# Counting edges two source blocks at a time, routers in column groups, zero matmuls around the ranks

### What is the reference?

```python
# L0: attention is masked by which edges exist
adj = jnp.zeros((N, N), dtype=bool).at[edge_index[0], edge_index[1]].set(True)
scores = jnp.where(adj[None], scores, NEG)
has_edge = adj.any(axis=1)
# L1, L2, L3: sums over the edges of a node; SAGE's is a mean
aggr = jax.ops.segment_sum(h[src], dst, num_segments=n) * inv_deg
# L0 and L3: a router picks experts
logits = flat @ router_w.T
topk_vals, topk_idx = jax.lax.top_k(logits, K)
```

### What does the change do?

*Counting.* The source one-hot is 256 columns wide: `low` is the source modulo 256, and its one is `scale`, 1 for the lower half of sources and 4096 for the upper. A product then holds two counts, as digits to base 4096, and a tile needs two products in place of four. A digit pair must fit into an fp32 sum, so the 68 tiles are cut into three groups of 23, which use banks 4, 5 and 6, 7 in turn; ScalarE reads a group out while the next one runs (`read_group`), scaled by 1/4096 and shifted. VectorE takes the digits apart (`counted`) by adding and subtracting a large number that rounds, and sums the groups.

*Routers.* The gate weights are padded with zeros to 32 columns (`pad`), and each feature block's product goes to PSUM partitions of its own, 32 apart. The four partial sums are added by the turn, which is now a matmul against `pile`, four stacked 8 x 8 identities.

*Zeros.* `RoutedFfn.tensor` issues nine zero matmuls ahead of the wait for `chosen` and seven behind the ranks.

```diff
+GATE = P // T
+HALF = N // 2
+DIGIT = 4096.0
+MIDDLE = 1472.0 / DIGIT
+ROUND = 1.5 * 2.0 ** 23
...
+    GROUPS = 3
+    GROUP = -(-ET // GROUPS)
...
+        self.digits = [sb(c, k, "digits", [P, 2, N]) for _ in range(self.GROUPS)]
+        self.high, self.more = [sb(c, k, n, [P, 2, N]) for n in ("high", "more")]
+        self.middle = sb(c, k, "middle", [P, 1])
+
+    def read_group(self, a, g):
+
+        bank = T + 2 * (g % 2)
+        for h in range(2):
+            m = a.activation(self.digits[g][:, h, :], self.k.ps[:, bank + h, :], ACT.Identity,
+                             bias=self.middle[:, 0:1], scale=1.0 / DIGIT)
+            if g == self.GROUPS - 1:
+                m.then_inc(self.copied.sem, 1)
+        if g < self.GROUPS - 1:
+            m.then_inc(self.read.sem, 1)
...
-            oh_s, oh_d = [[sb(c, k, n, [P, N], BF16) for _ in range(self.AHEAD)] for n in ("oh_s", "oh_d")]
+            oh_s, oh_d = [[sb(c, k, n, [P, w], BF16) for _ in range(self.AHEAD)] for n, w in (("oh_s", HALF), ("oh_d", N))]
+            upper, low, scale = [sb(c, k, n, [P, ET]) for n in ("upper", "low", "scale")]
...
+                    v.tensor_reduce(k.pile[:], k.ident[:].rearrange("p (j w) -> p w j", w=GATE)[:, 0:EXPERTS, :],
+                                    AX.X, ALU.add)
                     v.tensor_copy(k.onesb[:], k.ones[:])
                     v.tensor_copy(k.beforeb[:], k.before[:])
+                    v.memset(self.middle[:], -MIDDLE)
+                    ch.link(v.tensor_scalar(upper[:], k.drawn_src[:], float(HALF), None, ALU.is_ge))
+                    v.scalar_tensor_tensor(low[:], upper[:], -float(HALF), k.drawn_src[:], ALU.mult, ALU.add)
+                    v.tensor_scalar(scale[:], upper[:], DIGIT - 1.0, 1.0, ALU.mult, ALU.add)
...
-                        v.tensor_scalar(oh_s[u][:], k.ramp[:], k.drawn_src[:, i:i + 1], None, ALU.is_equal)
+                        v.tensor_scalar(oh_s[u][:], k.ramp[:, 0:HALF], low[:, i:i + 1], scale[:, i:i + 1],
+                                        ALU.is_equal, ALU.mult)
...
+                    for g in range(self.GROUPS - 1):
+                        a.wait_ge(self.grouped.sem, self.grouped.at(g + 1))
+                        self.read_group(a, g)
...
-                        for t in range(T):
-                            pe.matmul(k.ps[:, T + t, :], oh_s[u][:, t * P:(t + 1) * P], oh_d[u][:],
-                                      start=(i == 0), stop=(i == ET - 1))
+                        g, first = i // self.GROUP, i % self.GROUP == 0
+                        last = i == ET - 1 or (i + 1) % self.GROUP == 0
+                        if first and g >= 2:
+                            pe.wait_ge(self.read.sem, self.read.at(g - 1))
+                        for h in range(2):
+                            m = pe.matmul(k.ps[:, T + 2 * (g % 2) + h, :], oh_s[u][:, h * P:(h + 1) * P], oh_d[u][:],
+                                          start=first, stop=last)
+                        if last and g < self.GROUPS - 1:
+                            m.then_inc(self.grouped.sem, 1)
...
-        for t in range(T):
-            a.activation(k.C[:, t, :], k.ps[:, T + t, :], ACT.Copy).then_inc(self.copied.sem, 1)
+        self.read_group(a, self.GROUPS - 1)
...
+    def counted(self, v, ch):
+
+        k, high, more, rest = self.k, self.high, self.more, self.digits[0]
+        for g in range(self.GROUPS):
+            if g == self.GROUPS - 1:
+                v.wait_ge(self.copied.sem, self.copied.at(2))
+            digit, to = self.digits[g], more if g else high
+            ch.link(v.tensor_scalar(to[:], digit[:], ROUND, ROUND, ALU.add, ALU.subtract))
+            ch.link(v.tensor_tensor(digit[:], digit[:], to[:], ALU.subtract))
+            if g:
+                ch.link(v.tensor_tensor(rest[:], rest[:], digit[:], ALU.add))
+                ch.link(v.tensor_tensor(k.C[:, 2:4, :] if g == self.GROUPS - 1 else high[:], high[:], more[:], ALU.add))
+        ch.link(v.tensor_scalar(k.C[:, 0:2, :], rest[:], self.GROUPS * MIDDLE, DIGIT, ALU.add, ALU.mult))
...
-        v.wait_ge(self.copied.sem, self.copied.at(T))
-        for t in range(T):
-            v.tensor_scalar(k.no_edge[:, t, :], k.C[:, t, :].bitcast(F32), 0.0, -NEG, ALU.is_equal, ALU.mult)
+        self.counted(v, ch)
+        v.tensor_scalar(k.no_edge[:], k.C[:].bitcast(F32), 0.0, -NEG, ALU.is_equal, ALU.mult)
...
-        self.g = sb(c, k, "gate", [P, T, width])
+        self.g = sb(c, k, "gate", [P, T, GATE])
...
+    def pad(self, eng):
+
+        eng.memset(self.g[:, :, self.width:GATE], 0.0).then_inc(self.k.gate_padded.sem, 1)
...
-            m = pe.matmul(k.ps[0:width, bank, :], self.g[:, f, :], self.cols[:, f, :], start=(f == 0), stop=(f == T - 1))
+            m = pe.matmul(k.ps[f * GATE:(f + 1) * GATE, bank, :], self.g[:, f, :], self.cols[:, f, :],
+                          start=True, stop=True)
...
-            m = pe.transpose(k.ps[:, bank, t * 8:t * 8 + width], self.logits_at[0:width, t * P:(t + 1) * P],
-                             k.ident[0:width, 0:width])
+            m = pe.matmul(k.ps[:, bank, t * 8:t * 8 + width], self.logits_at[:, t * P:(t + 1) * P],
+                          k.pile[:, 0:width], start=True, stop=True)
...
-        a.activation(self.logits_at[0:self.width, :], k.ps[0:self.width, bank, :], ACT.Copy).then_inc(k.gate_rows.sem, 1)
+        a.activation(self.logits_at[:], k.ps[:, bank, :], ACT.Copy).then_inc(k.gate_rows.sem, 1)
...
+        keep_busy(pe, k, 3, 9)
...
+        keep_busy(pe, k, 3, 7)
...
+        self.r.pad(gp)
```

More of the change, by code:

```diff
@@ L307, in __init__ @@
         self.sums, self.inv = sb(c, k, "sums", [P, T, 8]), sb(c, k, "inv", [P, T])
+        self.grouped, self.read = signals(c, k, "counts_grouped", "counts_read")
+        self.digits = [sb(c, k, "digits", [P, 2, N]) for _ in range(self.GROUPS)]
[10 more added lines that the diff above has]
+            m.then_inc(self.read.sem, 1)
     def run(self, edges, early):
@@ L432, in done @@
     def done(self):
-        done((self.summed, 1), (self.copied, T))
+        done((self.summed, 1), (self.copied, 2), (self.grouped, self.GROUPS - 1), (self.read, self.GROUPS - 1))
 def keep_busy(pe, k, bank, n):
@@ L622, in columns @@
                             pe.wait_ge(counts.summed.sem, counts.summed.at(1))
-                        if counts is not None and bank + t >= T:
+                        if counts is not None and T <= bank + t < T + 2:
                             pe.wait_ge(counts.copied.sem, counts.copied.at(bank + t - T + 1))
@@ L900, in done @@
         k = self.k
-        done((k.gate_loaded, 32 if self.bias is not None else 16), (k.gate_mm, 1), (k.gate_rows, 1), (k.gate_turned, 1), (k.gate_ready, 1), (k.gate_exped, 1))
+        done((k.gate_loaded, 32 if self.bias is not None else 16), (k.gate_padded, 1), (k.gate_mm, 1), (k.gate_rows, 1), (k.gate_turned, 1), (k.gate_ready, 1), (k.gate_exped, 1))
 class RoutedFfn:
@@ L2874, in _ @@
                     weights(sp, e, e % 2)
+            @block.gpsimd
+            def _(gp):
+                r.pad(gp)
             @block.tensor
@@ L3035, in program @@
         k.pos_last = [Ticker(c.enter_context(nc.semaphore(f"position_last{u}"))) for u in range(2)]
-        k.gate_loaded, k.gate_mm, k.gate_rows, k.gate_turned, k.gate_ready, k.gate_exped = [Ticker(c.enter_context(nc.semaphore(n))) for n in (
-            "gate_loaded", "gate_mm", "gate_rows", "gate_turned", "gate_ready", "gate_exped")]
+        k.gate_padded, k.gate_loaded, k.gate_mm, k.gate_rows, k.gate_turned, k.gate_ready, k.gate_exped = [Ticker(c.enter_context(nc.semaphore(n))) for n in (
+            "gate_padded", "gate_loaded", "gate_mm", "gate_rows", "gate_turned", "gate_ready", "gate_exped")]
         k.gain_loaded = Ticker(c.enter_context(nc.semaphore("gain_loaded")))
@@ L3063, in program @@
         k.eps = sb(c, k, "eps", [P, 1])
+        k.pile = sb(c, k, "pile", [P, EXPERTS])
         k.row_st, k.row_mv = sb(c, k, "row_st", [P, T, 6]), sb(c, k, "row_mv", [P, T, 2])
```

3 lines of the change are left out of this document (2 added, 1 removed).

### What does the profiler show before the change?

One profiled execution on the slowest core, in us unless ns is written; L12 is line 12 of the kernel. 1 busy time (PEld: TensorE's weight loads), 2 busy tenths in 40 slices (PEclk: granted clock), 3 DMA queues, 4 the chain that ended last, 5 costly groups with the idle time before them and its releaser, 6 DMA issues. The chain is left out here.

```text
span 2031.8 us, 27351 instructions
## 1 busy us (share of the span) xinstructions
PE 1898.8 (93%) x8967; PEld 1042.6 (51%) x8967; DVE 952.7 (47%) x2888; ACT 499.7 (25%) x1379; POOL 318.8 (16%) x342
## 2 busy tenths in 40 slices
PE   8998997999989999999999799879789999979999
PEld 4454455766735434543453333334434444458876
DVE  7464455100069886998698721156432223240102
ACT  0153352111134361225224412137110000010000
POOL 0000000333407502740471000000000000010001
PEclk9999998999989999999999899989899999989999
DMA  4003008998358603740578199943352220089884
GB/s 165 1 1 104 1 2 333 399 358 328 118 170 268 179 1 129 238 119 1 150 214 284 41 329 386 386 144 127 124 180 80 88 88 0 0 311 403 326 316 157
DMA packets 180666, 358.02 MB, mean 176 GB/s; under 512 B 28816, under 2 KB 38304, under 8 KB 180524
## 3 DMA queue, kind: packets, MB, share of 16 engines
q1 hardware_dynamic: 157548, 285.94, 38.9%
q0 software_dynamic: 22976, 70.23, 11.6%
HBM read 334.43 MB, written 21.69 MB: 175 GB/s over the span
## 5 line engine op out<-in xcount | busy, mean ns | idle before, releaser
L1088 PEld LDWEIGHTS ps<-tokT,w 128*128 128x128 f32 x2304 | 259.8, 192 | 10.7 <-issue 6.7
L1088 PE MATMUL ps<-tokT,w 128*128 128x128 f32 x2304 | 260.6, 275 | 3.1 <-DVE tokT L1233 3.1
L1546 POOL DMA_INDIRECT w<-xl_d,src_i x216 | 213.3, 987 | 293.3 <-DMA xl_d<-XL 225.2
L1642 PE MATMUL ps<-XP,wide 128*128 (+1 forms) x456 | 185.2, 507 | 0.0
L1647 PE MATMUL ps<-w,ident 128*128 128x512 f32 x270 | 140.3, 601 | 8.2 <-DMA w<-xl_d,src_i 7.9
L1642 PEld LDWEIGHTS ps<-XP,wide 128*128 128x128 f32 x456 | 81.6, 189 | 72.6 <-issue 67.3
L1757 ACT ACTIVATE wide<-oht 128x128 fp32r<-128x128 bf16 x228 | 68.1, 308 | 196.9 <-PE ps L1647 176.9
L1311 POOL DMA_INDIRECT spread_d<-N,slot x12 | 11.8, 980 | 664.3 <-DVE slot L1192 661.2
L1107 PE MATMUL ps<-w,O 128*128 128x512 f32 x256 | 111.2, 592 | 0.0
L1919 DVE SCALAR_TENSOR_TENSOR w<-ps,w 128x512 f32<-128x512 f32 x144 | 98.1, 682 | 4.1 <-PE ps L1647 3.7
L1247 DVE TENSOR_TENSOR hT<-act,ps 128x512 f32<-128x512 f32 x20 | 13.8, 688 | 178.5 <-ACT act L1140 178.5
(11 more groups left out here) (518 smaller groups left out, 3051.4 us busy)
## 6 DMA issues: line engine op xcount, KB each, us to landing
w<-L_ffn_W SPq DMA_DIRECT2D x16, 2048.0 KB, 12.8
w<-L_ffn_W SPq DMA_DIRECT2D x8, 4096.0 KB, 17.6
w<-fc1T SPq DMA_DIRECT2D x32, 1024.0 KB, 14.2
w<-fc2T SPq DMA_DIRECT2D x30, 1024.0 KB, 14.2
w<-L_ffn_w_gate SPq DMA_DIRECT2D x20, 1024.0 KB, 9.2
w<-L_ffn_w_up SPq DMA_DIRECT2D x20, 1024.0 KB, 12.1
w<-L_ffn_w_down SPq DMA_DIRECT2D x10, 2048.0 KB, 15.2
w<-L_ffn_w SPq DMA_DIRECT2D x8, 2048.0 KB, 13.2
```

Of the source, the lines that this page charges most:

```text
L1088: m = pe.matmul(k.ps[:, 1 + (q * ins + i) % 4, s * P:(s + 1) * P], self.W1[u][i][:, f, (q * T + s) * P:(q * T + s + 1) * P], self.tokT[:, ...
L1546: gp.indirect_dma_start(self.G[:, u, :], None, k.xl_d, bass.IndirectOffsetOnAxis(ap=k.src_i[:, i:i + 1].bitcast(U32), axis=0)).then_inc(k. ...
L1642: m = pe.matmul(bank, self.wide[:, i % DEEP, :], self.XP[:, q].rearrange("p t n -> p (t n)")[:, bass.ds(at, D)], start=False, stop=(q == 1 ...
```

### How long did it take before?

| | us |
|---|---|
| median of 3 runs | 2035.28 |
| lowest and highest | 2035.04, 2037.95 |
| the profiled execution | 2033.54 |
| its span, first to last instruction | 2031.8 |

### What was expected?

TensorE, busy 93% of the span, was taken as the bound. Loop -24.1, three routers -6.1 and L0 FFN -1.6 make -31.8 us: 2033.54 to 2001.7, plus 1.7 for the median, 2003.5 us; 8-in-10 range 1999 to 2010.

### Faster or slower?

Run time went down by 1.6%.

| | before | after |
|---|---|---|
| median, us | 2035.16 (2032.65 to 2037.95, 4 runs) | 2002.01 (1999.71 to 2004.55, 4 runs) |
| profiled execution, us | 2033.54 | 1999.71 |
| its span, us | 2031.8 | 1998.0 |
| its mean granted clock | 0.974 | 0.978 |

The ratio is 0.9837, with an interval of 0.9818 to 0.9856: 33 us faster. 2003.5 us were predicted, with a range of 1999 to 2010.

A forecast was written before the change was run, and what follows sets the result against it.

The forecast's parts named there:

- The loop, -24.1 us: Counting loop at the start: two wide matmuls fewer per tile, VectorE bounding the middle tiles; it ends at 52.4 us.
- Rival B: Counting loop: the new one-hot form takes 0.39 us, the loop ends 5.8 us later, total 2009.3 us; chance 0.11.
- rival E: Counting loop: TensorE's clock stays at 1.2 GHz, loop ends near 85, total 2036 us or up to 2063; chance 0.03.
- The digits at nothing: Behind the loop: eleven VectorE operations, about 11.5 us, cost nothing under 15.9 us of VectorE idle time.
- The routers, -2.04 us each: Three routers: products in four column groups save 2.54 us, turns as fp32 matmuls add 0.5; -6.1 us together.
- the bound of 1.3: Router turns: upper bound in us for eight instructions by the slow-clock row, 8 x 0.17; 0.9 was taken.
- Rival C: Routers: column groups overlap only in part, five rounds instead of two, +1.3 us each, total 2007.4 us; chance 0.09.
- The estimate of 1.5 us by that figure: Router products by the skill page's 2.38 times: 1.5 us, so the three routers would give 4.8 us.
- L0's zeros, -1.6 us: L0 FFN: if zero matmuls hold the clock, token matmuls take 3.6 instead of 5.3 us.
- rival D: Zeros don't hold the clock, and the last FFN's token wait lowers it again, about 1.7 us; 2008.3 us; chance 0.14.
- The last FFN, -2.04 us: L3 FFN: second granule's token wait grows by what the clock gives, so only the router's 2.04 us come through.
- The sum: Whole kernel: -24.1 - 6.1 - 1.6 = -31.8 us from the profiled 2033.54 us.

The follow-up runs named there:

- second trace: Changed kernel run and profiled once more, nothing altered: 2002.6 us, ratio 0.984. The kernel before also got one: 2038.93 us in one run.
- longer chain: Changed kernel plus nine more VectorE additions on 1024 columns, scratch results only, ahead of the digit operations: 2010.99 us, ratio 0.9895.
- Count only: Only the counting change against the kernel before, with routers as before and no zero matmuls: 2008.2 us, ratio 0.986.
- no-zeros run: Changed kernel without both sets of zero matmuls (nine ahead of the choice, seven behind the ranks): 2003.57 us, ratio 0.9845.
- Fewer zeros: Changed kernel with five zero matmuls ahead of the choice in the last FFN and eight in L0, in place of nine: 2000.94 us, ratio 0.9841.

### Why was the prediction right, and where it was off?

**The loop, -24.1 us: -23.9 measured, and -24.2 in the second trace.** The time that the forecast interpolated, 340 ns for the one-hot with two scalars, was measured at 341 ns. VectorE's first one-hot came at 7.47 for a forecast 6.79 + 0.75 = 7.54, TensorE at 8.14 for 8.2, the tile at 0.53 for 0.54. One term was mis-sized: "for about 3 us TensorE runs at the low level". It ran there from 8.14 to about 13.3, some 5 us. Tile 12 then started at 16.90, not 16.2. VectorE, a little further ahead by then, gave most of it back, and the end is 52.6 for 52.4. Rival B (a slow form) is ruled out by the 341 ns, rival E (a clock that stays low) by the tiles from 13.70 on.

**The digits at nothing: right.** From 67.90 to the end of L468 at 79.6 they take 11.7 us for the 11.5 to 13 forecast. The longer chain shows that cover is the reason and that it was not wide: 6.9 us were left, where the forecast's figures leave 15.9 - 11.7 = 4.2. The forecast counted VectorE's idle time up to its last value addition, but TensorE's first turn waits only for the first one (`valued.at(e + 1)` with `e` = 0). Before, that one ended at 112.82, 8.85 us ahead of the turns at 121.67. With the 9.35 us ahead of the minima that makes 18.2 us of cover. Less 11.7, and with 0.2 that `no_edge` saves as one instruction, 6.7 are left; in the changed kernel's own trace the first addition ends at 91.11 and the turns start at 97.76, 6.65 us later.

**The routers, -2.04 us each: -1.9 by their rows.** Products 1.07 for 1.06 forecast; turns 1.06 in L0 and 0.95 in SAGE for 0.9. Where the router met the low clock the turns took 1.88 us, above the bound of 1.3: that came from the earlier trace rows' 5.31 us for 32, which are part at one level and part at the other. Rival C (groups that overlap in part) fell, since eight products in four groups take 1.07 us where one after another they took 3.60, 3.4 times faster. The Trainium skill, page "TensorE: Matmul & The Clock Gate", section "Measured speedup vs the span model", has 2.38 times for three column tiles and no figure for four. The estimate of 1.5 us by that figure came out too long: with four tiles the trace shows 1.07. SAGE's piece shrank by 3.9 us. It holds the products but not the turns, so 2.54 of them are the router; 1.5 are the norm's turns ahead of it, 3.53 us in the trace of before and 2.03 after, with no line changed. "Count only", with the old router, has the shorter norm's turns too (2.02 us) and took 80.62 there.

**L0's zeros, -1.6 us: right in size.** The token matmuls take 3.73 us for 3.6. The no-zeros run puts the zeros at 1.3 to 2.2 us; its token matmuls took 6.06 us, more than the 5.31 of the earlier trace rows. The half of rival D that said "the zeros don't hold the clock" was half true: the nine zeros ran at the low level for most of 3.79 us, and the ranks started 0.14 us after the choice; it was during them that the clock came back. The seven zeros behind the ranks (1.67 us) and the token matmuls profited.

**The last FFN, -2.04 us: nothing measured.** This step failed. From the first gate product to the second W1 the kernel before took 38.70 us and the changed one takes 38.64. The prediction said that the token wait would grow by what the clock gives and that "only the router's 2.04 us come through". The tokens did come 1.7 us earlier, 29.6 us behind the first gate product for 31.3 before. What took this back is the low clock behind the wait of 2.34 us: 0.51 in the window above, which makes L1166 1.5 us longer and the turns ahead of it 0.2. The zeros also held the tokens up. The nine of them outlast the choice: VectorE has `m` at 1760.14, and the ranks start at 1761.38, 1.2 us late, because the last FFN's choice is shorter than L0's (from the turns' end to `m` 2.1 us for 3.3) and its zeros ran at the low level (3.64 us). Fewer zeros mend both: the tokens come 0.9 us earlier, the product takes 7.03 us, and the second W1 comes 36.1 us behind the first gate product. No zeros at all give 37.2, so that nine zeros cost 1.4 us here and give 1.3 to 2.2 in L0. The part of rival D on TensorE's token wait ("lowers the clock once more, about 1.7 us") was right in place and size.

**The sum.** -31.8 us forecast, -33.8 between the first two traces. The last FFN came out 2.0 us worse than forecast, and the stretch from SAGE's mark to the last router, with SAGE's turns in it, gave +1.0 for +0.5. Against that stand 1.4 us more than forecast in SAGE's piece, and 3.2 from the stretch to the choice gate that a second trace does not show. So a real miss and luck cancel. The second traces of either kernel differ by 2034.00 - 1997.68 = 36.3 us, and what that has above 33.8 is before's bad L0 piece, so the agreement to 1.5 us between 2003.5 and 2002.01 is closer than the method is.

### What carries over to other kernels?

Halve the work of the engine that bounds a loop only after adding up what the engine that feeds it needs per turn, and cost an unseen form by interpolating between two rows of its neighbours: 341 ns came out for 340 that way. Filler matmuls that are to carry the clock over a wait must end before the wait does, so their number belongs to each call and not to the class: nine were right where the choice took longer and put the ranks 1.2 us late where it was shorter. And when single traces scatter by as much as a part is worth, compare the pieces between two marks in two traces of each kernel, the unchanged pieces first, since they show what luck is.
